# Turning the experts' rows on VectorE instead of TensorE, from 32x64 block loads

## The diff under test

Rows load as blocks: a block of 32 rows by 64 features lies on 32 partitions, and four blocks, one per 64 features, fill the 128. VectorE's transpose turns 32x32 squares in place of TensorE, once per half, into an SBUF buffer; ScalarE and VectorE split it once per half. The rows of W1 and W3 are put in the matching order on the host. The last nine columns (token, gates) load apart. The early turn of the first expert goes the same way.

```diff
-        for n in range(len(self.tiles)):
-            steps += [("down", n), ("scatter", n), ("xe_turn", n)]
+        steps += [("h_split", FT - 1, 1), ("xe_block", 0), ("w13_split", FT - 2), ("w13_split", FT - 1)]
+        for n in range(len(self.tiles)):
+            steps += [("down", n), ("scatter", n)] + self.turns_after(n)
...
+    def turns_after(self, n):
+
+        return [[("xe_turn", 0), ("xe_block", 1)], [("xe_turn", 1)]][n] if n < 2 else []
...
+            def load_blocks(to, row, n, signal):
+
+                rows = xe_rows[bass.ds(row, 32 * n), 0:D].rearrange("(a i) (b j) -> b i a j", i=32, b=4)
+                for b in range(4):
+                    sp.dma_start(to[32 * b:32 * b + 32, 0:DT * 32 * n].rearrange("p (a j) -> p a j", a=n),
+                                 rows[b]).then_inc(signal, 16)
...
                 elif kind == "load_xe":
-                    wait(sp, "pe", ex, ("xe_turn", n), 1)
+                    wait(sp, "dve", ex, ("xe_block", half), 1)
+                    load_blocks(xe_in[half], nxt * CAP + ROW0 + ex.cut.halves[half][0], ex.cut.blocks(half), moved[s])
...
+                if kind == "xe_block":
+                    half = a[0]
+                    wait(dve, "sp", ex, ("load_xe", half))
+                    if half:
+                        wait(dve, "dve", ex, ("xe_turn", 0))
+                    elif ex.i is not None:
+                        wait(dve, "dve", ex, ("xe_turn", 1), 1)
+                    made(turned(xe_turned, xe_in[half], ex.cut.blocks(half)), "dve", s)
...
+            def turned(to, rows, n):
+
+                return dve.transpose(to[:, 0:DT * 32 * n].rearrange("p (k a j) -> p k a j", k=DT, j=32),
+                                     rows[:, 0:DT * 32 * n].rearrange("p (a k j) -> p k a j", k=DT, j=32))
...
-                if kind == "xe_turn":
-                    n = a[0]
-                    r = ex.cut.fetched[n]
-                    wait(pe, "sp", ex, ("load_xe", n))
-                    for hf in range(DT):
-                        ins = pe.transpose(ps[BANK[s]][:, hf * r:(hf + 1) * r], xe[0:r, n, hf * P:(hf + 1) * P],
-                                           ident[0:r, 0:r])
-                    made(ins, "pe", s)
...
+    if name in ("L0_ffn_W1", "L0_ffn_W3"):
+        return a.reshape(E, P // 32, DT, 32, FF).transpose(0, 2, 1, 3, 4).reshape(E, D, FF)
```

```diff
-shift.5 early_turn.1 weigh.5 early_turn.2 early_turn.0 slots.5 counts early_up.0 early_split.0 early_up.1
+shift.5 early_block.0 weigh.5 early_turn.0 slots.5 counts early_up.0 early_split.0 early_up.1
```

More of the change, by code:

```diff
@@ L85 @@
 attn_out.3.4@7 router.3.1@4 router.3.2@6 attn_out.3.3@5 rank.4@7 xn2_turn.3.3@4 xn2_turn.3.4@6 router.3.3@5
-router.3.4@4 early_turn.1@6 early_turn.2@7 counts@5 early_turn.0@4 rank.5@6 early_up.0@0 early_up.1@2 early_up.2@6
+router.3.4@4 counts@5 rank.5@6 early_up.0@0 early_up.1@2 early_up.2@6
 early_up.3@4 early_up.4@0 early_up.5@2 early_up.6@6
@@ L126 @@
 gate_exp.3 head_norm.3.4 xn2_turn.3.0 ln2_apply.3.1 xn2_turn.3.2 xn2_turn.3.1 gate_exp.4 ln2_rsqrt.3.1 ln2_apply.3.3
-ln2_apply.3.4 xn2_turn.3.3 xn2_turn.3.4 early_turn.1 gate_exp.5 early_turn.2 early_turn.0 early_up.0 early_split.0
+ln2_apply.3.4 xn2_turn.3.3 xn2_turn.3.4 gate_exp.5 early_turn.0 early_up.0 early_split.0
 early_up.1 early_split.1 early_up.2 early_split.2 early_up.3 early_split.3 early_up.4 early_split.4 early_up.5
@@ L187 @@
 load_x.3.3 out.1.0 out.1.1 out.1.2 out.1.3 load_w13.1 out.1.4 load_txt.3 load_w2.0 out.2.1 out.2.0 out.2.2 out.2.3
-out.2.4 load_w2.1 out.3.0 out.3.1 out.3.2 out.3.4 out.3.3 early_load.2 early_load.0 early_load.1
+out.2.4 load_w2.1 out.3.0 out.3.1 out.3.2 out.3.4 out.3.3 early_load.0
 """
@@ L290 @@
 W2_AT = {0: [1, 2], 1: [3], 2: [4], 3: [5], 4: [6], 5: [7]}
-NEXT_EXPERT = {"load_w13", "w13_split", "load_xe", "xe_turn"}
-TRANSFERS = {"load_w13": 2, ("load_xe", 0): 2}
-EARLY = {"early_turn": "xe_turn", "early_up": "up", "early_split": "h_split", "w2_split": "w2_split"}
+NEXT_EXPERT = {"load_w13", "w13_split", "load_xe", "load_meta", "xe_block", "xe_turn"}
+TRANSFERS = {"load_w13": 2, "load_xe": 4, "load_meta": 3}
+EARLY = {"early_block": "xe_block", "early_turn": "xe_turn", "early_up": "up", "early_split": "h_split", "w2_split": "w2_split"}
 LATE = [k for k, (g0, _) in enumerate(ROUNDS) if g0 >= NC * (B - 1)]
@@ L318, in __init__ @@
                      [("w13_split", f) for f in range(HALF, FT)]
[L319 to L322, removed]
+        self.first = [("load_xe", 1), ("load_xe", 0), ("load_meta",)] + \
+                     [(kind, half) for half in range(2) for kind in ("xe_block", "xe_turn")]
         self.body0 = self.body_begun() if begun else self.body
-        self.turned_early = {s for s in self.first if s[0] == "xe_turn" and s[1] in early}
+        self.turned_early = {("xe_block", 0), ("xe_turn", 0)} if begun else set()
         self.done_early = {s for s in self.body if s[0] in ("load_w2", "w2_split")} | \
                           {s for s in self.body if begun and s[0] in ("up", "h_split") and s[2] == 0 and s[1] < EARLY_BLOCKS}
-        self.unused = {} if begun else {"up": EARLY_BLOCKS, "h_split": EARLY_BLOCKS, "xe_turn": EARLY_TILES}
+        self.unused = {} if begun else {"up": EARLY_BLOCKS, "h_split": EARLY_BLOCKS, "xe_block": 1, "xe_turn": 1}
         low = [s for s in self.body if s[0] == "scatter_low"]
@@ L331, in __init__, with blocks @@
         self.last_body[at:at] = low
+    def turns_after(self, n):
+        return [[("xe_turn", 0), ("xe_block", 1)], [("xe_turn", 1)]][n] if n < 2 else []
+    def blocks(self, half):
+        return -(-self.halves[half][1] // 32)
     def body_begun(self):
@@ L343, in body_begun @@
             if f == 2:
-                steps += [("take",)] + [("load_xe", n) for n in range(len(self.tiles))]
-        steps += [("h_split", FT - 1, 1)]
+                steps += [("take",), ("load_xe", 0), ("load_xe", 1), ("load_meta",)]
+        steps += [("h_split", FT - 1, 1), ("xe_block", 0)]
         for n in range(len(self.tiles)):
-            steps += [("down", n), ("scatter", n), ("xe_turn", n)]
+            steps += [("down", n), ("scatter", n)] + self.turns_after(n)
             if n == 2:
@@ L366, in expert_body @@
             if f == HALF:
-                steps += [("take",)] + [("load_xe", n) for n in range(len(self.tiles))]
-        steps += [("h_split", FT - 1, 1), ("w13_split", FT - 2), ("w13_split", FT - 1)]
+                steps += [("take",), ("load_xe", 0), ("load_xe", 1), ("load_meta",)]
+        steps += [("h_split", FT - 1, 1), ("xe_block", 0), ("w13_split", FT - 2), ("w13_split", FT - 1)]
         for n in range(len(self.tiles)):
-            steps += [("down", n), ("scatter", n), ("xe_turn", n)]
+            steps += [("down", n), ("scatter", n)] + self.turns_after(n)
             if n == 2:
@@ L373, in expert_body @@
         return steps + [("scattered",)]
-EARLY_TILES = 3
 WHOLE = Cut((CAP // 2, CAP - CAP // 2), False)
@@ L379 @@
 EXPERT, NT = WHOLE.body, len(WHOLE.tiles)
+SIDE = 32 * max(cut.blocks(half) for cut in (WHOLE, SHORT) for half in range(2))
 BANK = {}
@@ L383 @@
     BANK["down", _t] = 4 + _t % 2
-    BANK["xe_turn", _t] = 6 + _t % 2
 EXPERT_PARTS = {
-    "load_w13": {"sp": 16}, "load_w2": {"sp": 16}, "load_xe": {"sp": 16}, "take": {"dve": 2},
+    "load_w13": {"sp": 16}, "load_w2": {"sp": 16}, "load_xe": {"sp": 16}, "load_meta": {"sp": 16},
+    "take": {"dve": 2}, "xe_block": {"dve": 1},
     "w13_split": {"act": 1, "pool": 1}, "w2_split": {"act": 1, "pool": 1},
-    "xe_turn": {"pe": 1, "act": 1, "dve": 1}, "up": {"pe": 1, "act": 1, "dve": 1},
+    "xe_turn": {"act": 1, "dve": 1}, "up": {"pe": 1, "act": 1, "dve": 1},
     "h_split": {"act": 1, "dve": 1}, "down": {"pe": 1, "dve": 1}, "scatter": {}, "scatter_low": {}, "scattered": {"pool": 1},
@@ L556, in fusion_kernel @@
             for i, width in enumerate((CAP // 2, CAP - CAP // 2)):
-                xe_hi.append(sb(f"xe_hi{i}", [P, DT, width], F32R, stack=inner))
-                xe_lo.append(sb(f"xe_lo{i}", [P, DT, width], F32R, stack=inner))
+                xe_hi.append(sb(f"xe_hi{i}", [P, DT, SIDE], F32R, stack=inner))
+                xe_lo.append(sb(f"xe_lo{i}", [P, DT, SIDE], F32R, stack=inner))
                 h_hi.append(sb(f"h_hi{i}", [P, FT, width + (0 if i else P // 2)], F32R, stack=inner))
                 h_lo.append(sb(f"h_lo{i}", [P, FT, width], F32R, stack=inner))
-            assert 2 * (FT + DT) * CAP // 2 + FT * P // 2 <= 4 * DT * L + NC * 24 * HD + DT * LP
-            assert 2 * (FT + DT) * CAP + FT * P // 2 <= 4 * DT * L + 4 * DT * L + 2 * NC * 24 * HD + 2 * DT * LP
+            assert 2 * FT * CAP // 2 + 2 * DT * SIDE + FT * P // 2 <= 4 * DT * L + NC * 24 * HD + DT * LP
+            assert 2 * FT * CAP + 4 * DT * SIDE + FT * P // 2 <= 4 * DT * L + 4 * DT * L + 2 * NC * 24 * HD + 2 * DT * LP
         att_flat = att[:, :, :, :, :].rearrange("p r j n t -> p (r j n t)")
```

(113 more changed lines are left out.)

## The program it belongs to

```python
logits = jnp.clip(xf @ Wr, -CLAMP, CLAMP)
top_v, top_i = jax.lax.top_k(logits, 2)
# softmax over the two, position of each token in its expert, cap = 680
xe = jnp.zeros((E, cap + 1, D)).at[experts, pos_safe].set(xf[tokens])[:, :cap]
h  = silu(einsum('ecd,edf->ecf', xe, W1)) * einsum('ecd,edf->ecf', xe, W3)
ye = einsum('ecf,efd->ecd', h, W2)
out = zeros((T, D)).at[tokens].add(wk[:, None] * ye[experts, pos])
```

## The kernel as it stood

| | |
|---|---|
| median of three runs | 591.35 us |
| profiled execution | span 591.0 us, beside timed runs of 590.81, 591.35 and 595.16 us |
| TensorE busy | 566.8 us, 96% |
| VectorE, ScalarE, GpSimd busy | 377.3, 335.4, 343.1 us |
| chain that ended last, by engine | TensorE 91%, VectorE 5%, issue 2%, ScalarE 1% |
| chain, experts' lines | L1951 (up) 48%, L1998 (down) 15%, L1993 (down) 3%, L1972 (turns) 1% |
| DMA packets | 44,587, of which under 512 B 4,529 |

### One profiled run, no edit

The page is one execution under the profiler, slowest core; times in us unless marked ns, Lnnn a source line. Parts: engine busy times, 40 slices in busy tenths (PEclk is TensorE's granted clock), DMA queues, the critical chain, the costliest instruction groups (busy, mean ns, idle before and its releaser), DMA issues.

```text
span 591.0 us, 13921 instructions
## 1 busy us (share of the span) xinstructions
PE 566.8 (96%) x4846; PEld 528.9 (89%) x4846; DVE 377.3 (64%) x1008; ACT 335.4 (57%) x892; POOL 343.1 (58%) x399
## 2 busy tenths in 40 slices
PE   8989999999899999779999999999999999999995
PEld 6988888888788867578999999999999999999995
DVE  4657866878667977765636739458377385583551
ACT  3788786557768865324627537356265374562540
POOL 8334414311867874552396759676776686777415
PEclk9999999999999999659999999999999999999999
DMA  7992402200302111224463650823715608323104
GB/s 269 250 298 78 153 10 67 102 20 19 130 28 73 61 49 39 76 85 138 153 149 87 192 115 12 260 31 83 206 15 188 115 6 264 33 65 78 19 2 48
DMA packets 44587, 60.09 MB, mean 102 GB/s; under 512 B 4529, under 2 KB 33137, under 8 KB 44530
## 3 DMA queue, kind: packets, MB, share of 16 engines
q1 hardware_dynamic: 36850, 49.50, 27.0%
q0 software_dynamic: 7680, 9.86, 9.9%
HBM read 41.30 MB, written 18.05 MB: 100 GB/s over the span
## 4 chain that ended last, share of the span: by engine, by line
PE 91%; DVE 5%; issue 2%; ACT 1%; POOL 0%; ACTq 0%; POOLq 0%; DVEq 0%
PE ps L1951 48%; PE ps L1998 15%; PE ps L2192 3%; PE ps L2178 3%; PE ps L2137 3%; PE ps L1993 3%; PE ps L2173 2%; PE ps L2086 2%; PE ps L2185 1%; PE ps L2207 1%; PE ps L1972 1%; PE ps L2153 1%; PE ps L2226 1%; PE ps L2200 1%; PE ps L2103 1%
## 5 line engine op out<-in xcount | busy, mean ns | idle before, releaser
L1951 PE MATMUL ps<-sb_xe_hi,sb_rounded 128*128 128x256 f32 (+1 forms) x1024 | 206.0, 296 | 0.0
L1951 PEld LDWEIGHTS ps<-sb_xe_hi,sb_rounded 128*128 128x128 f32 x1024 | 165.9, 190 | 0.0
L1951 PE MATMUL ps<-sb_xe_lo,sb_rounded 128*128 128x320 f32 (+1 forms) x512 | 151.4, 296 | 0.0
L1951 PEld LDWEIGHTS ps<-sb_xe_lo,sb_rounded 128*128 128x128 f32 x512 | 97.1, 190 | 0.0
L1998 PE MATMUL ps<-sb_rounded,sb_h_hi 128*128 128x256 f32 x512 | 94.2, 285 | 0.0
L1461 DVE TENSOR_TENSOR sb_dec<-ps,sb_gate 128x256 f32<-128x256 f32 (+1 forms) x121 | 55.2, 456 | 54.5 <-ACT sb_gate L1165 51.4
L1165 ACT ACTIVATE sb_gate<-ps 128x256 f32<-128x256 f32 (+1 forms) x121 | 49.2, 407 | 66.2 <-PE ps L1951 65.4
L999 POOL DMA_INDIRECT out_rows<-sb_att,sb_s_token x40 | 61.8, 1545 | 29.1 <-DVE sb_att L1472 22.6
L1998 PEld LDWEIGHTS ps<-sb_rounded,sb_h_hi 128*128 128x128 f32 x512 | 78.3, 188 | 0.0
L1491 DVE TENSOR_TENSOR sb_h_lo<-sb_dec,sb_h_hi 128x256 fp32r<-128x256 f32 x128 | 69.6, 544 | 4.2 <-ACT sb_h_hi L1426 3.8
L1998 PE MATMUL ps<-sb_rounded,sb_h_lo 128*128 128x256 f32 x256 | 71.9, 281 | 0.0
(11 more groups left out here) (226 smaller groups left out, 1143.3 us busy)
## 6 DMA issues: line engine op xcount, KB each, us to landing
sb_raw<-in_L_ffn_W SPq DMA_DIRECT2D x16, 512.0 KB, 5.9
sb_x_in<-in_L_ffn_W SPq DMA_DIRECT2D x16, 512.0 KB, 4.4
sb_x_in<-in_x SPq DMA_DIRECT2D x14, 512.0 KB, 3.9
xe_rows<-sb_xr SPq DMA_DIRECT2D x3, 1457.5 KB, 13.3
sb_att<-xe_rows SPq DMA_DIRECT2D x32, 132.5 KB, 2.2
sb_xn<-in_L_ffn_W SPq DMA_DIRECT2D x8, 512.0 KB, 4.2
sb_h<-in_L_ffn_W SPq DMA_DIRECT2D x8, 512.0 KB, 4.9
out_rows<-sb_h SPq DMA_DIRECT2D x16, 128.0 KB, 1.7
```

The costliest lines, as they stand in the source:

```text
L1951: ins = pe.matmul(out_ap, lhs, rhs, start=(first and i == 0), stop=(last and i == n - 1))
```

## Measured

Run time went down by 1.0%.

The changed kernel takes 588.57 us (median of 12 runs, 584.50 to 590.38), the kernel before beside it 594.92 us (median of 12). The ratio is 0.9898, with a 95% interval of 0.9877 to 0.9919: some 6 us, or 1.0%, less. One of the twelve runs of the kernel before was slow, at 902.28 us, and is left out of the ratio. The profiled executions span 591.0 and 587.3 us.

A forecast was written before the change was run, and what follows sets the result against it. The prediction took TensorE to be the chain of waits in the experts almost without a break. From 591.35 us it took off 8.1 for transposes and added 1 for the early load and turn: 584.0 us, between 580.0 and 590.0.

The forecast's parts named there:

- 37 pairs of transposes at 0.22 us, 8.1 us, all on the path: In the experts, all 74 TensorE transposes go, 0.22 us per pair for 37 tiles: 8.1 us gained on the chain.
- Two turns per expert fall in VectorE's idle time and cost nothing: In the experts, two VectorE turns, some 2 us per expert, run while TensorE multiplies by the second weights; counted as nothing.
- The loads in 256-byte pieces arrive in time: Experts' row loads, issued from 366.62 us: first half has over 8 us, second some 4 us more; both arrive in time.
- Ahead of the experts the new load and turn cost 1 us: Before the first products at 264.69 us, held by the ranking, the longer new load and turn are charged 1 us.
- The way to the other side: Late pieces stall VectorE; TensorE waits 2 us at seven expert changes: 598 us; chance 0.11 of slower by over 1%.

## Afterwards

### Why the prediction was right, and where it was not

The forecast was 584.0 us from 591.35, a gain of 1.24%; measured were 588.57 us, inside the range of 580.0 to 590.0, and a ratio of 0.9898 (0.9877 to 0.9919), a gain of 1.0%. Whether the gain is over 1%, to which the forecast gave 0.65, the interval does not decide. Of the 4.6 us between 584.0 and 588.57, 3.6 us are the level of the runs: beside the changed kernel the kernel before took 594.92 us. The main cause is the one forecast: in the experts TensorE is the chain, and each pair of transposes taken from it gives its 0.22 us back. With 35 pairs of TensorE transposes put back into the changed kernel and nothing else undone, the ratio was 1.0002 (0.9972 to 1.0033) and an expert's period, from one expert's first down product to the next one's, went from 38.5 back to 39.6 us.

- **37 pairs of transposes at 0.22 us, 8.1 us, all on the path: right for 35 of them.** The kernel before with the transposes left out, and all else kept, took 585.03 us, a ratio of 0.9859 (0.9803 to 0.9914); from the third expert to the last the five periods fell from 198.22 to 192.82 us, and in the changed kernel to 192.58 us, 1.13 us for five pairs. The first two pairs, at the start of the first expert, were worth less than their 0.44 us: the stretch that holds them fell from 15.10 to 14.98 us when they were left out.
- **Two turns per expert fall in VectorE's idle time and cost nothing: the step that failed, at one place.** No turn was on the chain at the later changes of expert, but one was at the start of the first expert. There the turn of the second half of the rows stands behind a branch, where the kernel has just picked its program by the number of rows found, with nothing to hide under: VectorE's turn 0.72 us, ScalarE's copy 0.64 us, VectorE's subtraction 0.70 us, one after the other. TensorE runs the one block of up products of the first half that is left, and then waits 1.3 us. The stretch from the last up product run ahead to the first down product grew from 15.10 to 16.24 us; with that one turn left out it was 14.90 us. The prediction counted the two pairs of transposes there as gained and did not ask what the new turn would have ahead of it on VectorE.
- **The loads in 256-byte pieces arrive in time: right, from a wrong start.** No turn waited for a load. But the loads were taken to leave at 366.62 us, as before; they left at 342.35 us, since only the small columns still wait for the token numbers to be taken. So the next expert's loads met the last scatter-adds of the first one. With the loads held back until these had landed, GpSimd's pause from its last scatter-add to its next split went from 7.12 to 6.33 us, and the first two experts' periods together from 78.02 to 77.40 us. The kernel before without its transposes took 77.08 us there, so about two thirds of the loss is shown to be this. The other 0.3 us lies at the second expert's first down tile, 2.36 us against 1.94, where TensorE waited for a split on VectorE; its first step ran beside a split on GpSimd and took 0.87 us in place of 0.43. GpSimd was 1.1 us behind by its last scatter-add already; why stays open.
- **Ahead of the experts the new load and turn cost 1 us: mis-sized.** The ranking held the first up product after as before: its last matmul ended at 266.66 us, and the early turn's last step at 266.32 us. The term was about zero. What was really given back came at the two places above: 1.26 us at the first expert (16.24 against 14.98 us without transposes) and 0.94 us at the second (78.02 against 77.08 us). That the 1 us covered part of it is luck.
- **The way to the other side, VectorE standing at its turn and TensorE waiting 2 us at each change of expert, did not come:** over 16 turns VectorE was idle 1.1 us ahead of them, and every later period is as short as without transposes.

The Trainium skill, in "VectorE: DVE Perf Modes", section "The three transpose paths", says that VectorE's transpose turns 32x32 blocks each by itself and never a whole 128x128 tile. This kernel agrees: the load had to lay the blocks on their partitions and the weights' rows had to be reordered, and then one instruction turned 128x640 elements in 0.84 us. The Trainium skill's rule on the same page, section "Rules for kernel authors", is to turn a 128x128 tile on TensorE if PSUM will do as the place it goes to. Here the measurement decides the other way: TensorE was the chain, VectorE was not, and moving the turn gave 1.0%.

### What to carry to other kernels

Where one engine is the chain without a break, what an operation costs there is its time on the chain (0.22 us for a pair of transposes, each of which shows 0.27 us in the trace), and moving it to an engine with idle time gives just that, as long as the new place has something to hide under. So look apart at the first pass, where the pipeline is not yet full: there the same steps are a serial chain. And when a load loses a wait, ask what it will now run beside.

### What the runs showed of the hardware

- Loads of 80 KB in pieces of 256 bytes landed in 2.1 us when they ran behind the scatter-adds; loads of 132.5 KB in whole rows had landed in 2.2 us in the kernel before. In the changed kernel, beside scatter-adds and weights, the loads of 80 KB took 4.6 us. The Trainium skill, in "DMA: Bandwidth & Descriptors", section "Specifications", gives 512 B as the least size for full rate. No run here shows that: 2.2 KB of the small columns landed in 2.1 us too, so these landings tell nothing of the rate.
- A scatter-add issued by GpSimd and awaited by it feels such loads: from the last scatter-add of the first expert to its next split GpSimd took 7.1 to 7.5 us in three executions with the loads beside it, and 6.3 us with the loads held back.
- VectorE's subtraction of 128x256 elements took 0.43 us with GpSimd idle and 0.87 us beside a split on GpSimd, at the same step of the second expert.
- VectorE's transpose of 128x512 fp32 elements took 0.71 us, of 128x640 elements 0.84 us, in SBUF.
